# Reordering the projections, the hand-over into attention, and the first feed-forward section of a transformer layer

### Which function is being tuned?

```python
xn = layernorm(x)                                    # x: (4, 4096, 1024)
q = ln(silu(xn @ Wq) per head); k = ln(silu(xn @ Wk) per head); v = silu(xn @ Wv)
wp = silu(xn @ Wwin + bwin)                          # 32 columns: width, sharpness
soft_mask = sigmoid((width - |rel|) * sharp)         # 17 positions around each row
attn = softmax(q.k/8 - (1 - soft_mask) * 10000)
a = silu((attn . v) @ Wout)
h = fix8(piecewise_gelu(fix8(xn @ w1 + b1)))         # fix8: round to 1/256; 4096 columns
out = x + a + fix8(h @ w2 + b2)
```

### Which lines change?

Block one: statistics, deviation and normalization of an x tile are issued some units earlier than its transposes, and the normalization moves behind the sums in VectorE's order. The halo rows are taken ahead of tile 15. The last units are ordered q14, k14, k halo, q15, window projection, k15, v14, v15, v halo. The mask argument and tanh of round 0 and the score matmuls of rounds 0 and 1 move from block two into the end of block one. Block two: the last three rounds of TensorE's loop each start with one W1 step. Block three: W1 of the first section uses four PSUM banks instead of two; GpSimd writes the sum over `att` instead of over `xe`, so an x load waits for the sum before it (`f_r`) and not for the store; `att` waits for its store four steps back; the four W1 loads and the one of woB are issued in GpSimd's loop at steps 1, 5, 9, 13 and 17 and not ahead of it; the first two W2 pieces are loaded ahead of the loop into the space of `b2b`.

```diff
+        units = [(p, t) for p in range(3) for t in range(4)]
+        units += [(p, t) for t in range(4, 14) for p in range(3)]
+        units += [(0, 14), (1, 14), (1, 16), (0, 15), (3, 0), (1, 15), (2, 14), (2, 15), (2, 16)]
...
+        def steps(lag, late):
+            at = [(late.get(k, 3 * k - lag), k) for k in range(4, 17)]
+            return {i: [k for j, k in at if j == i] for i in range(NU + 5)}
+
+        stats_at = steps(10, {16: 36})
+        dev_at = steps(7, {16: 38})
+        norm_at = steps(7, {16: 39})
+        turn_at = steps(2, {15: 40, 16: 43})
...
+        EARLY = 3
+
+        def ps1(g):
+            return PA[:, (g % 4) * 512:(g % 4 + 1) * 512] if g < FC else PB[:, (g % 2) * 512:(g % 2 + 1) * 512]
...
                 for i in range(NU + 2):
-                    if i % 3 == 0 and 4 <= i // 3 + 1 <= 16:
-                        x_norm(i // 3 + 1)
                     if i - 2 in ends:
                         scale(ends[i - 2])
-                    if i % 3 == 2 and 4 <= (i + 4) // 3 <= 16:
-                        x_stats((i + 4) // 3)
+                    for k in stats_at[i]:
+                        x_stats(k)
...
                     if i in ends:
                         variance(ends[i])
...
+                    for k in norm_at[i]:
+                        x_norm(k)
...
+                pe.wait_ge(p_silu, NU - 1)
+                pe.wait_ge(t_cp, n_ev)
+                pe.wait_ge(k_halo, 1)
+                for n in range(2):
+                    score_products(pe, n)
...
+                    if 2 <= n < NT:
+                        pe.wait_ge(c_lg, n - 1)
+                        score_products(pe, n)
+                    if it >= NT:
+                        if it == NT:
+                            pe.wait_ge(f_w1ld[0], 16)
+                            pe.wait_ge(c_lg, NT)
+                        w1_step(pe, it - NT)
...
                 def x_load(u):
                     if u >= 2:
-                        sync.wait_ge(f_rst[u % 2], 16 * (u // 2))
+                        sync.wait_ge(f_r, u - 1)
...
                 def r_store(u):
                     sync.wait_ge(f_r, u + 1)
-                    sync.dma_start(out=res[rows(u % 16), (u // 16) * 512:(u // 16 + 1) * 512], in_=xe[u % 2][:]
-                                   ).then_inc(f_rst[u % 2], 16)
+                    sync.dma_start(out=res[rows(u % 16), (u // 16) * 512:(u // 16 + 1) * 512], in_=att[u % 4][:]
+                                   ).then_inc(f_rst[u % 4], 16)
...
                 for u in range(29):
+                    x_load(u + 2)
                     r_store(u)
-                    if u + 2 < 32:
-                        x_load(u + 2)
-                sync.wait_ge(s_w2b, 16 * 16)
                 sync.wait_ge(f_womm, 32)
-                w2_load(0)
-                w2_load(1)
-                w2_load(2)
-                w2_load(3)
+                for c in range(2, 6):
+                    w2_load(c)
...
-                            if g >= 2:
+                            if 4 <= g < FC:
+                                pe.wait_ge(f_hm, g - 3)
+                            elif g >= FC + 2:
                                 pe.wait_ge(f_hm, g - 1)
...
                         if u >= 4:
-                            a.wait_ge(f_r, u - 3)
+                            a.wait_ge(f_rst[u % 4], 16 * (u // 4))
                         a.activation(att[u % 4][:], pso(u), AF.Tanh).then_inc(f_silu_t, 1)
...
-                gp.dma_start(out=woB[:].rearrange("p (kc j) -> p kc j", j=512),
-                             in_=Wout.rearrange("(kc p) j -> p kc j", p=128)[:, :, 512:1024]).then_inc(s_wo[1], 16)
-                for q in range(4, 8):
-                    w1_load(gp, q)
                 for st in range(NG):
                     g = st
                     if 2 <= st < 34:
                         u = st - 2
                         gp.wait_ge(f_silu, u + 1)
                         gp.wait_ge(f_xld[u % 2], 16 * (u // 2 + 1))
-                        gp.tensor_tensor(xe[u % 2][:], att[u % 4][:], xe[u % 2][:], ALU.add).then_inc(f_r, 1)
+                        gp.tensor_tensor(att[u % 4][:], att[u % 4][:], xe[u % 2][:], ALU.add).then_inc(f_r, 1)
+                    if st == 5:
+                        gp.dma_start(out=woB[:].rearrange("p (kc j) -> p kc j", j=512),
+                                     in_=Wout.rearrange("(kc p) j -> p kc j", p=128)[:, :, 512:1024]).then_inc(s_wo[1], 16)
+                    if st in (1, 9, 13, 17):
+                        w1_load(gp, {1: 4, 9: 5, 13: 6, 17: 7}[st])
```

More of the change, by code:

```diff
@@ L182, in build_nc @@
         f_xld = [sem("f_xld0"), sem("f_xld1")]
-        f_rst = [sem("f_rst0"), sem("f_rst1")]
+        f_rst = [sem("f_rst%d" % i) for i in range(4)]
         f_rld = [sem("f_rld0"), sem("f_rld1")]
@@ L247, in pair_units @@
-        def pair_units(b):
-            e = pair_end(b)
-            return [e] if b == 16 else [e - 1, e]
+        wtmp = at("wtmp", LO, [128, E], F32)
+        units = [(p, t) for p in range(3) for t in range(4)]
+        units += [(p, t) for t in range(4, 14) for p in range(3)]
+        units += [(0, 14), (1, 14), (1, 16), (0, 15), (3, 0), (1, 15), (2, 14), (2, 15), (2, 16)]
+        NU = len(units)
+        UW = units.index((3, 0))
+        xo = [t for t in range(15)] + [16, 15]
+        xk = {t: k for k, t in enumerate(xo)}
@@ L251, in rows_of @@
+        lns = [i for i in range(NU) if units[i][0] < 2]
+        ln_of = {i: l for l, i in enumerate(lns)}
+        pairs = [lns[2 * b:2 * b + 2] for b in range(15)] + [lns[30:31], lns[31:33]]
+        pair_of = {u: b for b, p in enumerate(pairs) for u in p}
+        ends = {p[-1]: b for b, p in enumerate(pairs)}
+        evicted = {i: sum(j != UW for j in range(i + 1)) for i in range(NU)}
         def rows_of(t):
             return 128 if t < NT else 16
[L254 to L261, removed]
@@ L264, in build_nc, with shape_of @@
-        ev_x = {t: t for t in range(4)}
+        def shape_of(b):
+            return (16, 16) if b == 15 else (128, 32)
+        due = {i: [] for i in range(NU + 5)}
+        for e, b in ends.items():
+            for k, u in enumerate(pairs[b]):
+                due[e + 4 + k].append(u)
+        def steps(lag, late):
+            at = [(late.get(k, 3 * k - lag), k) for k in range(4, 17)]
+            return {i: [k for j, k in at if j == i] for i in range(NU + 5)}
+        stats_at = steps(10, {16: 36})
@@ L265, in build_nc @@
+        dev_at = steps(7, {16: 38})
+        norm_at = steps(7, {16: 39})
+        turn_at = steps(2, {15: 40, 16: 43})
+        ev_x = {k: k for k in range(4)}
         ev_n = {}
@@ L267, in build_nc @@
         for i in range(NU + 5):
-            if i % 3 == 1 and 4 <= (i + 2) // 3 <= 16:
-                ev_x[(i + 2) // 3] = n_ev
+            for k in turn_at[i]:
+                ev_x[k] = n_ev
                 n_ev += 1
-            if due(i) is not None:
-                ev_n[due(i)] = n_ev
+            for u in due[i]:
+                ev_n[u] = n_ev
                 n_ev += 1
@@ L282, in heads, with w1_step, hj, over_j @@
             return t[0:np_, :].rearrange("p (h d) -> p h d", d=D)
+        dm = [at("dm%d" % i, WORK + (40320, 30720, 33792)[i], [128, 768], F32) for i in range(3)]
+        EARLY = 3
+        def ps1(g):
+            return PA[:, (g % 4) * 512:(g % 4 + 1) * 512] if g < FC else PB[:, (g % 2) * 512:(g % 2 + 1) * 512]
+        def w1_step(pe, g):
+            s, i = g // FC, g % FC
+            for kc in range(EC):
+                ins = pe.matmul(ps1(g), w1t[:, (i // 4) * 4096 + kc * 512 + (i % 4) * 128:(i // 4) * 4096 + kc * 512 + (i % 4 + 1) * 128],
+                                xnT[:, kc * T + s * SEC:kc * T + (s + 1) * SEC], start=(kc == 0), stop=(kc == EC - 1))
+            ins.then_inc(f_w1mm, 1)
+        def hj(t):
+            return t[:].rearrange("p (h j) -> p h j", j=WK)
+        def over_j(t):
+            return t.unsqueeze(2).broadcast_to([128, H, WK])
+        def scores(n):
+            return PA[:, (n % 2) * 1024:(n % 2 + 1) * 1024]
+        def mask_arg(gp, n):
+            if n >= 3:
+                gp.wait_ge(c_lg, n - 2)
+            hs = slice(n * H, (n + 1) * H)
+            graw.step(gp.tensor_tensor(hj(dm[n % 3]), cR[:].unsqueeze(1).broadcast_to([128, H, WK]),
+                                       over_j(width[:, hs]), ALU.subtract))
+            graw.join(gp)
+            gp.tensor_tensor(hj(dm[n % 3]), hj(dm[n % 3]), over_j(nshp[:, hs]), ALU.mult).then_inc(c_arg, 1)
+        def mask(a, n):
+            a.wait_ge(c_arg, n + 1)
+            a.activation(dm[n % 3][:], dm[n % 3][:], AF.Tanh).then_inc(c_tanh, 1)
+        def score_products(pe, n):
+            for c in range(8):
+                for sub in range(4):
+                    for par in range(2):
+                        q0 = n * E + c * 128 + 32 * sub
+                        k0 = c * (T + 16) + n * 128 + 32 * sub
+                        p0 = 64 * par
```

(87 more changed lines are left out.)

139 lines of the change are left out of this document (60 added, 79 removed).

### What did one profiled run look like?

How to read it: one execution, slowest core, us unless ns; L and a number is a source line. 1 busy time by engine, 2 the same in 40 slices (tenths; PEclk the granted TensorE clock), 3 DMA queues, 4 the chain that set the end, 5 groups by cost and what they waited for, 6 DMA issues and landing times.

```text
span 924.6 us, 17469 instructions; the slowest of 8 cores (913.3 to 924.6 us)
## 1 busy us (share of the span) xinstructions
PE 776.2 (84%) x5740; PEld 380.9 (41%) x5808; DVE 635.4 (69%) x838; ACT 583.1 (63%) x817; POOL 371.0 (40%) x265
## 2 busy tenths in 40 slices
PE   0798988898913556866999799999999999999998
PEld 0344444444413456422333244444444444444443
DVE  3394788888839898244788575877888677685522
ACT  1497788888844566563777576666676766667300
POOL 1141323322367451425887644434443444444100
PEclk9999999999965555789999899999999999999999
DMA  8973243332349922695444532342523324242792
GB/s 186 189 110 114 68 104 91 93 95 58 69 83 151 160 72 71 109 168 146 151 145 129 161 118 84 91 149 77 163 80 115 125 86 155 81 126 88 185 336 108
DMA packets 80952, 113.06 MB, mean 122 GB/s; under 512 B 7744, under 2 KB 56896, under 8 KB 80608
## 3 DMA queue, kind: packets, MB, share of 16 engines
q1 hardware_dynamic: 62768, 83.48, 29.1%
q0 software_dynamic: 15072, 25.23, 18.3%
q10 hardware_dynamic: 3024, 3.24, 1.0%
HBM read 116.15 MB, written 29.39 MB: 157 GB/s over the span
## 4 chain that ended last, share of the span: by engine, by line
PE 38%; DMA 15%; POOL 2%; DVE 2%; issue 2%; SPq 0%; ACT 0%; DVEq 0%; POOLq 0%; ACTq 0%
PE PA L904 21%; PE PB L879 16%; DMA res<-xe 8%; DMA xe<-xm 4%; POOL xe L1045 2%; DMA out<-xe 2%; DMA xe<-res 2%; DVE ghi L936 1%; DVE yo L970 0%; DMA w2t<-w2b 0%; DVE hm L979 0%; POOL ghi L1047 0%; PE PT L889 0%; DVE xt L951 0%; SPq L814 0%
## 5 line engine op out<-in xcount | busy, mean ns | idle before, releaser
L1047 POOL TENSOR_TENSOR ghi<-ghi,glo 128x512 f32<-128x512 f32 x128 | 193.4, 1511 | 196.6 <-ACT ghi L1021 196.6
L879 PE MATMUL PB<-xnT,w1t 128*128 128x512 bf16 x1003 | 241.4, 381 | 5.8 <-DVE hm L979 2.8
L1003 ACT ACTIVATE ix<-PB,b1i 128x512 bf16<-128x512 f32 x128 | 88.0, 688 | 155.6 <-PE PB L879 110.7
L979 DVE SCALAR_TENSOR_TENSOR hm<-PB,b1s,ix 128x512 int32<-128x512 f32 x128 | 96.2, 751 | 98.3 <-ACT ix L1003 91.1
L879 PEld LDWEIGHTS PB<-xnT,w1t 128*128 128x128 bf16 x1024 | 100.4, 98 | 127.7 <-issue 9.5
L936 DVE SCALAR_TENSOR_TENSOR ghi<-hm,ghi 128x512 f32<-128x512 int32 x128 | 120.3, 940 | 23.8 <-POOL ghi L1047 23.8
L332 POOL TENSOR_TENSOR sv<-sv,bmean 128x1024 f32<-128x1024 f32 (+1 forms) x33 | 62.0, 1896 | 179.9 <-DVE bvar L379 179.9
L904 PE MATMUL PA<-w2t,hidA 128*128 128x512 bf16 x502 | 122.3, 383 | 6.7 <-DMA w2t<-w2b 6.0
L940 DVE SCALAR_TENSOR_TENSOR yq<-glo,ghi 128x512 int32<-128x512 f32 x128 | 93.9, 734 | 0.2
L1018 ACT ACTIVATE glo<-ix,cg 128x512 f32<-128x512 bf16 x128 | 91.2, 712 | 0.3
L1021 ACT ACTIVATE ghi<-ix,cg 128x512 f32<-128x512 bf16 x128 | 91.2, 712 | 0.0
(11 more groups left out here) (110 smaller groups left out, 1110.0 us busy)
## 6 DMA issues: line engine op xcount, KB each, us to landing
w2t<-w2b SPq DMA_DIRECT2D x100, 256.0 KB, 2.9
xr<-xm SPq DMA_DIRECT2D x16, 512.0 KB, 7.9
w2b<-w POOLq DMA_DIRECT2D x16, 512.0 KB, 6.3
w1t<-w POOLq DMA_DIRECT2D x8, 1024.0 KB, 18.9
xe<-xm SPq DMA_DIRECT2D x32, 256.0 KB, 3.1
res<-xe SPq DMA_DIRECT2D x32, 256.0 KB, 2.9
w2big<-w2b SPq DMA_DIRECT2D x14, 512.0 KB, 11.5
vw<-v_s SPq DMA_DIRECT2D x32, 192.0 KB, 3.7
```

Source lines behind the costliest of these rows:

```text
L879: ins = pe.matmul(ps1(g), w1t[:, (i // 4) * 4096 + kc * 512 + (i % 4) * 128:(i // 4) * 4096 + kc * 512 + (i % 4 + 1) * 128], xnT[:, kc * T ...
L979: v.scalar_tensor_tensor(hm[g % 3][:], ps1(g), b1s[:, i:i + 1], ix[g % 3][:], ALU.add, ALU.subtract).then_inc(f_hm, 1)
L1003: a.activation(ix[g % 3][:], ps1(g), AF.Identity, bias=b1i[:, g % FC:g % FC + 1], scale=1.0).then_inc(f_ix, 1)
L1047: gp.tensor_tensor(ghi[g % 3][:], ghi[g % 3][:], glo[g % 3][:], ALU.subtract).then_inc(f_dg, 1)
```

### What were the times without the change?

| what | before |
|---|---|
| median of 3 runs (range) | 929.86 us (927.53 to 934.94) |
| profiled execution | 926.11 us; span of its slowest core 924.6 us |
| TensorE / VectorE / ScalarE / GpSimd busy | 776.2 / 635.4 / 583.1 / 371.0 us |
| in 180 to 220 us (40 us): TensorE / VectorE / ScalarE busy | 35.51 / 34.47 / 34.25 us, clock 1.00 |
| in 260 to 380 us: granted clock | 0.50 |
| in 300 to 340 us (40 us): VectorE busy | 35.16 us |
| in 380 to 420 us: TensorE busy, clock, share of the DMA engines | 31.56 us, 0.88, 1.08 |
| in 420 to 460 us: the same | 30.85 us, 0.96, 0.45 |
| in 378 to 524 us: DMA share of the hardware queue, of the software queue | 34.6%, 26.6% |
| in 500 to 520 us: one W1 step and one output-projection step | every 3.81 us |

### What happened to the run time?

The edit saved 2.8% of the run time.

The changed kernel took 905.8 us (median of 4 runs), the kernel before 932.4 us in the same comparison; the ratio is 0.972, with a 95% interval of 0.966 to 0.978. It is faster, by about 26 us, and not by the 45 us forecast.

The account below looks back on a forecast made before the run. The prediction took three stretches lying one behind the other, block three's first section paced by TensorE and the shared chain after the change: 929.9 - 24 (section) - 12 (block one) - 9 (hand-over) = 885 us, range 868 to 903 us.

Parts of the forecast that it names:

- The first section, from the first W1 matmul: Block three, first W1 matmul to first W2 matmul: 148 us falls to 124 us, 24 us less.
- the ring of store and load: Block three's first section: each x load waits for a store from the same buffer; GpSimd idles 43.8 us for x loads.
- the five weight loads queued ahead: Block three's first section: five weight loads ahead of the loop fill the DMA engines; the change spreads them.
- the 3.6 to 3.9 us forecast: Block three's first section: pace per step, set by TensorE and the shared chain, with GpSimd needing 3.0 us.
- The 6 us wait for W2: End of block three's first section: a 6 us wait for W2, forecast to be gone.
- Hand-over into the attention: End of window projection to first logits: 16.3 us falls to about 7 us, 9 us less.
- W1 steps in the attention's last rounds: W1 steps moved there run at half clock and delay those rounds by about what they save later: 0.
- Block one: 12 of the 18.7 us that TensorE waits for normalized x.: Block one: TensorE waits 18.7 us for normalized x; VectorE and ScalarE, busy 86%, leave 12 us to win.
- The strongest way to a slower kernel: Block three's first section: TensorE keeps half clock, 512 matmuls take 233 us, kernel 994 us; slower by over 1%: chance 0.02.

### Why the kernel got faster, and by less than forecast

Spans here are medians of the eight cores. "First feed-forward section" is the stretch in which W1 steps and output-projection steps alternate, up to the first W2 matmul.

**The main cause of the measured outcome** is that in the first feed-forward section the load of the next x no longer waits for the store out of the same buffer. Counted from the first output-projection matmul, the section went from 145.8 to 126.0 us. With the sum put back over `xe` and the load back behind the store, in SyncE's order too, and everything else as changed, it took 148.1 us and the kernel 933.7 us, ratio 0.998 (0.994 to 1.002) to the kernel before: the whole gain hangs on this part. With the changes of block three alone the kernel took 911.0 us, ratio 0.972, as the whole change.

The prediction's points, one by one:

- *The first section, from the first W1 matmul, shrinks by 24 us, from 148 to 124 us.* Right, or nearly so. With block three alone changed it went from 149.2 to 128.3 us, 20.9 us less. The forecast named two causes side by side, the ring of store and load and the five weight loads queued ahead; they are far from equal. With the weight loads back ahead of the loop the changed kernel's section took 130.2 us, 4.2 us more; with the ring back it took 148.1 us, 22.1 us more, and was no shorter than before although the weight loads were spread. A step takes 126.0 / 32 = 3.94 us, just above the 3.6 to 3.9 us forecast. The 6 us wait for W2 is gone, as forecast.
- *Hand-over into the attention: 9 us less, to about 7 us.* Right. From the end of the last projection to the first logits pass 7.4 us, where 16.2 us passed.
- *W1 steps in the attention's last rounds run at half clock and give back what they save: 0.* Half right. Only the first of the three ran at half clock (3.60 us for 8 matmuls); the two after it took 1.90 us each, and the first output-projection matmuls behind them ran at full clock too. From the end of the attention's last matmul to the first W2 matmul passed 127.7 us, and 130.0 us in the kernel with block three alone changed, whose W1 steps all come later; the attention's last rounds grew by 0.5 us. That is some 2 us of gain; no run takes these steps back alone.
- *Block one: 12 of the 18.7 us that TensorE waits for normalized x.* This is the step that failed. The waits for x are gone after the start, and yet from the first unit to the end of the last projection block one takes 230.7 us where it took 225.2 us: 5.6 us more and not 12 us less. In the steady part, the 27 units from the q unit of row tile 4 to that of tile 13, the step was right in kind but half as large: it went from 117.8 to 111.8 us, 6.0 us less. There TensorE's waits for x, 12.0 us, gave way to 5.8 us of waits for ScalarE's copy out of the transpose slots (slowest core of each kernel). But the same reordering made a stall at the start (first v unit to q unit of tile 4: 23.0 to 28.4 us) and one at the end (q unit of tile 13 to that of tile 15: 26.3 to 33.4 us), 12.4 us together. With block one left as before and block three changed, the two stretches took 24.2 and 26.3 us. In both, TensorE waits for ScalarE's copy out of one of the two transpose slots, which comes late in ScalarE's fixed order, behind a variance that VectorE owes it (waits of 1.8 and 2.7 us) or a v store (7.8 us); and after three of the four long stops (2.2, 5.2, and 2.7 with 3.6 us) TensorE's next unit takes 5.3 to 6.3 us and not 3.6. The forecast took the room to win from the busy shares of the steady stretch and applied it to the whole block; at the ends the order differs, and busy shares say nothing about order.
- *The strongest way to a slower kernel, a half clock through the section.* It didn't come: the granted clock is 1.00 from 380 to 460 us on the slowest core.

The sum: 23.0 us less from the attention's last matmul to W2, 8.9 less in the hand-over and 1.6 less in the rest, against 5.6 more in block one, 1.5 more in the attention's rounds and 1.8 more ahead of the first unit, gives 24.6 us, close to the 24 us between the medians of the spans (920.2 to 896.4 us). The attention's 1.5 us can't be told from noise: with its instructions unchanged it grew by 3 us in the kernel with block three alone changed. Nor is the later start, 28.7 to 30.5 us, the change's: with blocks one and two left as before the first unit started at 30.9 us. Against the 45 us forecast 20 us are missing, and 17.6 of them are block one's. With its 5.6 us more in place of 12 us less, the forecast would have come to 929.9 - 24 - 9 + 6 = 903 us, 3 us below what was measured.

What stays open is whether block one has an order without these stalls. With the v store ahead of the x load, the stretch from the first v unit to the q unit of tile 4 fell by 2.5 us; moving the x chain of the first tiles as well, and then of the last ones, moved the stalls and left the time at 907 us. How far VectorE itself binds at the start isn't settled: from 60 to 83 us it is busy for 21.1 of 23 us in the changed kernel and for 18.0 before, while over 60 to 100 us it seems to have room (23.5 of 40 us). Open too is what the four PSUM banks and the early W2 pieces are worth, since neither was taken back alone.

### What carries over to other kernels?

Look for rings: a buffer that is loaded, summed into, stored and loaded again makes every transfer's latency part of the pace; writing the sum into another buffer that is already there, with the load issued ahead of the store, took that latency off the path, and then stores of 9 us cost the section only 4 us. When a wait of TensorE is removed by issuing its producers earlier, go through the first and last rounds of the loop by themselves, with the order of every engine and of the queue that issues the transfers: what a steady state gains can be lost at its two ends. And price a removed wait with what stands next in line for the same instruction, here the copy that empties the transpose slot.

### What did the runs show of the hardware?

Some of VectorE's operations grew longer as the section got denser, and their operands tell which. In the kernel before, in 378 to 526 us, and in the changed kernel, in 378 to 505 us (durations min/median/max in ns):

```profile
L936 DVE SCALAR_TENSOR_TENSOR ghi<-hm,ghi x32: 684/693/1676, 388.8 to 524.3; 128x512 f32<-128x512 int32 x32
```

```profile
L992 DVE SCALAR_TENSOR_TENSOR ghi<-hm,ghi x30: 677/776/2428, 385.7 to 501.6; 128x512 f32<-128x512 int32 x30
```

```profile
L1036 DVE SCALAR_TENSOR_TENSOR hm<-PA,b1s,ix x32: 750/751/752, 381.3 to 502.5; 128x512 int32<-128x512 f32 x32
```

```profile
L1043 DVE SCALAR_TENSOR_TENSOR att<-att,PT x31: 673/687/689, 385.1 to 504.5; 128x512 f32<-128x512 f32 x31
```

The operation whose two inputs lie in SBUF takes up to 2.4 us, and its median rose from 693 to 776 ns; the two that read one input from PSUM keep their time to 16 ns. GpSimd's sum over x went from a mean of 1387 to 1550 ns, but its other sum of two SBUF buffers, in `ghi`, from 1609 to 1340 ns. The Trainium skill, page "SBUF — State Buffer", section "SBUF: two separate sides", says that VectorE and GpSimd share one pair of ports, which a VectorE operation with two SBUF inputs and a GpSimd operation each hold for a whole instruction. VectorE's durations agree with it, long ones only where both inputs are in SBUF; no run here switched one of the two engines off. What this costs a step of the section isn't shown. VectorE's busy time in the 40 us from 420 us rose from 26.63 to 34.12 us: its two operations with both inputs in SBUF, `ghi` and `yq`, went there from means of 692 and 881 ns to 1091 and 1112 ns, while the two with an input in PSUM kept 751 and 684 ns, and 40 instructions fall into the stretch where 37 did.

After a stall of a few us TensorE often loses more than the stall. In the changed kernel's block one idle times of 2.74 and 3.60 us, with 1 us of transposes between, were followed by a unit of 6.28 us, and the granted clock was 0.53 in 213 to 218 us and 0.60 in 218 to 225 us. A unit at the full 2.4 GHz takes 3.62 us; part of each slow one ran at 1.2 GHz. It isn't so each time: after 2.15 us of idle time the next unit took 5.30 us, but after 4.02 us, at 78.8 us, it took 3.62 us.
